# An adaLN block with a bidirectional Mamba and routed attention: the modulation's loads and the first tokens first in the load queue, the first batch's norm ahead of the modulation

### Which function is being tuned?

```python
# x: (8, 1024, 256); c: (8, 256); wmod: (256, 6*256)
mod = (silu(c) @ wmod).reshape(8, 6, 1, 256)
sa, ca, ga, sb, cb, gb = (mod[:, i] for i in range(6))
ga = (2 * (ga >= 0) - 1) * maximum(abs(ga), 0.25)   # gb likewise
h = layernorm(x) * (1 + ca) + sa
# attn: layernorm(h)*g + b, a forward and a backward Mamba (d_inner 512, 16 states), summed onto h
x = x + ga * attn(h)
h = layernorm(x) * (1 + cb) + sb
# ffn: 16 routed experts (cosine gate on normalize(sim_matrix)) give q, k, v; causal attention; experts' output
x = x + gb * ffn(h)
```

### What does the change do?

The loads of `sim`, `cT`, `gates` and `wmod` are issued first, under a semaphore of their own (`mod_weights_in`, 4 transfers of 16), and the first batch's tokens right behind them; the other weights follow. TensorE and ScalarE wait for those four before the modulation, and for all weights later. VectorE does the first batch's statistics before it takes the modulation out of PSUM, and GpSimd does their power before its once-only work on `sim`. The first batch's `p_st`, `p_pw` and the issue of the token load are left out of the prologue.

```diff
+        s_wm = sem("mod_weights_in")
...
-            pairs += [(norm[:], a["norm"]), (simraw, a["sim"]), (cT, a["cT"]), (wmod, a["wmod"]),
-                      (sgate[:], a["gates"].partition_broadcast(P)), (rank[:], a["rank"].partition_broadcast(P))]
+            pairs += [(norm[:], a["norm"]), (rank[:], a["rank"].partition_broadcast(P))]
+
+            for dst, src in ((simraw, a["sim"]), (cT, a["cT"]), (sgate[:], a["gates"].partition_broadcast(P)),
+                             (wmod, a["wmod"])):
+                sp.dma_start(dst, src).then_inc(s_wm, 16)
+            sp.dma_start(bufx[:], a["x"][0:1, :, :].rearrange("a (t p) c -> p (a t) c", p=P)).then_inc(s_x, 16)
             for dst, src in pairs:
                 sp.dma_start(dst, src).then_inc(s_w, 16)
...
-            def x_ld(b, s, k, *_):
+            def x_ld(b, s, k, bk, tn, seg):
                 need(sp, pe_["FO"], done(b - 2, PER["FO"], NT - 1))
                 need(sp, s_base, (b) * 16)
-                sp.dma_start(bufx[:], tokens(a["x"], b)).then_inc(s_x, 16)
+                if seg != "prologue":
+                    sp.dma_start(bufx[:], tokens(a["x"], b)).then_inc(s_x, 16)
                 need(sp, s_pb, done(b - 1, 4, 3))
                 sp.dma_start(modp[:], row(b, 0, 3)).then_inc(s_modp, 16)
...
-            pe.wait_ge(s_w, WEIGHTS[0])
+            pe.wait_ge(s_wm, 64)
...
             pe.wait_ge(s_vc, 9)
+            pe.wait_ge(s_w, WEIGHTS[0])
...
-            act.wait_ge(s_w, WEIGHTS[0])
+            act.wait_ge(s_wm, 64)
             act.wait_ge(s_pc, 2)
             act.activation(cT, cT, ACT.Silu).then_inc(s_ac, 1)
             act.activation(simsq, simraw, ACT.Square).then_inc(s_ac, 1)
             act.activation(sgate[:], sgate[:], ACT.Sigmoid)
             act.preload_act_table_set(EXP_LN)
+            act.wait_ge(s_w, WEIGHTS[0])
...
-            pool.wait_ge(s_ac, 3)
-            for i in range(2):
-                ins = pool.tensor_scalar(aneg[i][:], aneg[i][:], -1.0, None, ALU.mult)
-            ins.then_inc(s_pc, 1)
...
+            p_pw(0)
+            pool.wait_ge(s_vc, 1)
+            pool.tensor_tensor(simrn, simrn, mhalf[:], ALU.pow).then_inc(s_pc, 1)
...
+            pool.wait_ge(s_ac, 3)
+            for i in range(2):
+                ins = pool.tensor_scalar(aneg[i][:], aneg[i][:], -1.0, None, ALU.mult)
+            ins.then_inc(s_pc, 1)
+            pool.wait_ge(s_vc, 9)
+            pool.wait_ge(s_w, WEIGHTS[0])
...
         def _(dve):
+            dve.wait_ge(s_c, 1)
...
+            p_st(0)
             dve.wait_ge(s_pec, 1)
             dve.tensor_copy(simrn, hT[0][:, 0:NE]).then_inc(s_vc, 1)
```

More of the change, by code:

```diff
@@ L1338, in p_pw @@
                 power(mvx, 0, b, s_aggx, s_pwv, s_pw)
+            p_pw(0)
+            pool.wait_ge(s_vc, 1)
+            pool.tensor_tensor(simrn, simrn, mhalf[:], ALU.pow).then_inc(s_pc, 1)
+            pool.wait_ge(s_pc, 3)
+            pool.tensor_scalar(simrn, simrn, 1e12, None, ALU.min).then_inc(s_pc, 1)
+            pool.wait_ge(s_pc, 4)
+            pool.tensor_tensor(simn[:], simraw, simrn.unsqueeze(1).broadcast_to([P, KD, NE]), ALU.mult)\
+                .then_inc(s_pc, 1)
+            pool.wait_ge(s_ac, 3)
[4 more added lines that the diff above has]
+            pool.wait_ge(s_w, WEIGHTS[0])
             def p_pw2(b, s, i, *_):
@@ L1439, in core @@
                     .then_inc(s_in, 1)
-            walk("POOL", pool, {"p_pw": p_pw, "p_pw2": p_pw2, "l_pw": l_pw, "p_h": p_h, "p_base": p_base, "dg": dg, "ad": ad,
+            walk("POOL", pool, {"p_pw": lambda b, s, k, bk, tn, seg: None if seg == "prologue" else p_pw(b), "p_pw2": p_pw2, "l_pw": l_pw, "p_h": p_h, "p_base": p_base, "dg": dg, "ad": ad,
                         "dm": dm, "yo": yo, "l_h": l_h, "l_rn": l_rn, "M": M, "FO": FO}, core, lambda: None)
@@ L1446, in _, with stats, p_st @@
         def _(dve):
+            dve.wait_ge(s_c, 1)
+            def stats(src, mv, b, s_st, s_ag, parts=1, i=0):
+                tiles = range(NT // parts * i, NT // parts * (i + 1))
+                for t in tiles:
+                    ins = dve.bn_stats(stx[:, t, :], src[:, t, :])
+                ins.then_inc(s_st, 1)
+                wait_apart(dve, (s_st, done(b, parts, i)))
+                for t in tiles:
+                    ins = dve.bn_aggr(mv[:, t, :], stx[:, t, :])
+                ins.then_inc(s_ag, 1)
+            def p_st(b, *_):
+                dve.wait_ge(s_x, 16 * (b + 1))
+                stats(bufx, mvx, b, s_stx, s_aggx)
+            p_st(0)
             dve.wait_ge(s_pec, 1)
@@ L1478, in _ @@
             dve.engine_nop().then_inc(s_vc, 1)
[L1480 to L1493, removed]
             def p_st2(b, s, i, *_):
@@ L1663, in core @@
                     read_out(b, r - READ)
-            walk("DVE", dve, {"p_st": p_st, "p_st2": p_st2, "yT": yT, "yo": yo,
+            walk("DVE", dve, {"p_st": lambda b, s, k, bk, tn, seg: None if seg == "prologue" else p_st(b), "p_st2": p_st2, "yT": yT, "yo": yo,
                        "l_st": l_st,
```

### What did one profiled run look like?

One profiled execution on the slowest core, in us unless ns is written; L12 is line 12 of the kernel. 1 busy time (PEld: TensorE's weight loads), 2 busy tenths in 40 slices (PEclk: granted clock), 3 DMA queues, 4 the chain that ended last, 5 costly groups with the idle time before them and its releaser, 6 DMA issues. The chain is left out here.

```text
span 4875.9 us, 72553 instructions
## 1 busy us (share of the span) xinstructions
PE 4251.6 (87%) x22704; PEld 3132.3 (64%) x22704; DVE 4193.7 (86%) x5936; ACT 2956.9 (61%) x5136; POOL 3538.0 (73%) x2993
## 2 busy tenths in 40 slices
PE   4777788998899888998889988999889988899786
PEld 1455456775677656776567756776567765677585
DVE  1888899988999889998899889998899988998941
ACT  3666665667655676566755676556765666656501
POOL 3767877688766897768876788678976688767611
PEclk7888899999999999999999999999999999999887
DMA  2111111111111111111111111111111111111100
GB/s 68 39 38 43 47 51 51 48 52 56 51 45 53 57 47 46 51 51 51 47 53 50 48 48 60 45 55 54 51 42 50 51 53 52 51 49 49 42 29 18
DMA packets 149157, 236.35 MB, mean 48 GB/s; under 512 B 19592, under 2 KB 70792, under 8 KB 147376
## 3 DMA queue, kind: packets, MB, share of 16 engines
q1 hardware_dynamic: 148784, 231.72, 15.2%
HBM read 205.40 MB, written 26.26 MB: 48 GB/s over the span
## 5 line engine op out<-in xcount | busy, mean ns | idle before, releaser
L1438 POOL TENSOR_TENSOR binp<-dub,brow 128x512 f32<-128x512 f32 x2048 | 2576.0, 1275 | 842.5 <-DVE hst L1660 689.1
L1289 ACT ACTIVATE dec<-dtb,aneg 128x512 f32<-128x512 f32 x2048 | 1398.3, 689 | 981.6 <-DVE hst L1660 973.9
L1067 PE MATMUL hT<-ident,hst 128*128 128x128 f32 x8192 | 1282.2, 286 | 355.0 <-DVE acc L1640 312.0
L1067 PEld LDWEIGHTS hT<-ident,hst 128*128 128x128 f32 x8192 | 983.2, 146 | 834.1 <-DVE hst L1660 451.6
L1660 DVE TENSOR_TENSOR_SCAN hst<-dec,carry,binp 128x512 f32<-128x512 f32 x1024 | 1288.1, 1271 | 151.4 <-ACT dec L1289 91.1
L1660 DVE TENSOR_TENSOR_SCAN hst<-dec,binp 128x512 f32<-128x512 f32 x1024 | 1225.9, 1210 | 178.3 <-ACT dec L1289 71.7
L1640 DVE SCALAR_TENSOR_TENSOR acc<-hT,ct,acc 128x512 f32<-128x512 f32 x1536 | 1115.5, 726 | 61.4 <-PE hT L1067 56.9
L1005 PE MATMUL side<-wexp,h2T 128*128 128x192 f32 x3800 | 709.1, 332 | 17.1 <-DVE bufh L1591 13.6
L1005 PEld LDWEIGHTS side<-wexp,h2T 128*128 128x128 f32 x3800 | 622.3, 193 | 51.6 <-DVE bufh L1591 27.8
L894 PE MATMUL side<-upad,cdiag 128*128 128x512 f32 x1024 | 478.5, 597 | 4.1 <-issue 3.1
L1269 ACT ACTIVATE wgt<-hT,ct 128x512 f32<-128x512 f32 x512 | 345.2, 674 | 23.6 <-PE hT L1067 23.1
(11 more groups left out here) (219 smaller groups left out, 4809.7 us busy)
## 6 DMA issues: line engine op xcount, KB each, us to landing
brow<-b_scratch SPq DMA_DIRECT2D x512, 256.0 KB, 3.2
wexp<-in_wqkv SPq DMA_DIRECT2D x64, 384.0 KB, 4.2
hyt<-partial_scratch SPq DMA_DIRECT2D x128, 128.0 KB, 2.9
bufx<-in_x SPq DMA_DIRECT2D x8, 1024.0 KB, 5.7
partial_scratch<-bufx SPq DMA_DIRECT2D x8, 1024.0 KB, 5.8
partial_scratch<-hyt SPq DMA_DIRECT2D x64, 128.0 KB, 1.8
wexp<-in_wo SPq DMA_DIRECT2D x8, 1024.0 KB, 5.9
out<-ft SPq DMA_DIRECT2D x64, 128.0 KB, 1.8
```

What stands on the lines that cost most here:

```text
L1067: mm = pe.transpose(hT[hbank(q)][:, j * P:(j + 1) * P], hst[:, i % 2, j, t * P:(t + 1) * P], ident[:])
L1289: act.activation(dec[r % DRING][:], dtb[:, s % 2, j, :], ACT.Exp, scale=aneg[s // 2][:, j, n:n + 1]).then_inc(s_dec, 1)
L1438: pool.tensor_tensor(binp[:, r % RING, :], dub[:, s % 2, j, :], brow[:, i % BROWS, :], ALU.mult)\
```

### How fast was the old version?

| what | value |
|---|---|
| time, median of 3 runs | 4877.92 us (4876.69 to 4884.95) |
| the profiled execution: its own time, its span | 4878.47 us, 4875.9 us |
| busy share of the span: PE, DVE, POOL, ACT | 87%, 86%, 73%, 61% |
| mean granted TensorE clock, share of full speed | 0.946 |
| granted clock in the stretches 20 to 40, 40 to 60, 60 to 80, 80 to 100 us | 0.75, 0.50, 0.64, 0.96 |
| mean rate of the DMA engines from 5 to 15 us | about 377 GB/s |
| load of `wmod`: issue at 8.33 us, size, issue to landing | 1536 KB, 7.8 us |
| load of the first tokens `bufx`: issue at 34.91 us, size, issue to landing | 1024 KB, 5.4 us |
| first matmul of U, first scan of the first batch | 70.47 us, 120.83 us |

### What happened to the run time?

Run time stayed within half a per cent, down by 0.44%.

The changed kernel takes 4859.03 us (median of 5, 4847.57 to 4866.79) against 4880.62 us of the kernel before (median of 5, 4876.69 to 4884.95). The ratio is 0.9956, 95% interval 0.9939 to 0.9973: 21.5 us less, between 13 and 30 us. The profiled execution of it took 4866.79 us, the longest of its five.

What follows compares the result with a forecast made beforehand. The prediction took the kernel's start as a serial chain in which nearly every engine waits; its two terms together start modulate at 29.6 instead of 48.69 us, so 4878 - 19 = 4859 us, 8 times in 10 between 4853 and 4866 us.

Steps and rivals of the forecast that it cites:

- First term: Prologue: the modulation waits for four loads instead of all; wmod lands at about 8 us, the store at about 22 us.
- Tokens and statistics off the path: Prologue: tokens land at 10 to 11 us, their statistics end before TensorE has finished, so VectorE is hardly late.
- Second term: Behind the modulation's store: token loading, statistics, power and norm leave the path; modp lands at 29.6 us, cdiag ends at 28.3.
- Carried to the end: From first scan through all batches: no slack, so the whole 19 us shift reaches the end, 4859 us.
- The other side: First batches: TensorE's granted clock stays low longer or engines clash, ending about 4890 us; slower by over 0.2%: chance 0.03.

### Why was the prediction right?

The forecast was 4859 us, 19 us or 0.4% less than before; measured were 4859.03 us and, against the runs of the kernel before beside it (median 4880.62 us), 21.5 us less (13 to 30). That the time agrees to a tenth of a microsecond is luck: the forecast started from 4878 us, 2.6 us under those runs, and took off 2.5 us less than was measured, and the interval of the gain is 17 us wide.

**Main cause.** The start of this kernel is one serial chain: land all weights, make the modulation, store it, load the first tokens, take their statistics, power and norm, and modulate. The change takes two pieces out of it. First, the modulation waits only for its own four loads, which stand first in the queue. Second, the norm of the first tokens is done before the modulation comes back from DRAM. GpSimd began to modulate the first tokens at 30.07 us instead of 48.69 us, and the first scan came at 102.06 us instead of 120.83 us, 18.77 us earlier. Each piece alone moved the first scan about half as far: with only the modulation's loads moved ahead 8.37 us, with only the norm moved ahead 8.48 us, and the timed runs gave 11.7 us (7 to 16) and 12.2 us (8 to 16). The two sum to 16.9 us and not to 18.8 us, and most of what lacks is the modulation itself: from ScalarE's start to the store it took 14.9 us in both of these traces, 14.1 us in the kernel before and 14.5 us in the changed one.

**First term, the loads.** It said that wmod would land at about 8 us and the store go out at about 22 us. wmod landed at 9.3 us and the store was issued at 23.84 us, 9 us earlier than before instead of 10.7 us. The landing was 1.3 us later than estimated, and the rest of the delay lies in the modulation, 14.5 us from ScalarE's start to the store where 14.1 us had been read from the kernel before. The estimate allowed wmod 5.9 us from issue to landing, only 0.9 us more for 1536 KB than the 5.0 us of the first load of 1024 KB; it took 7.2 us.

In a run with the same semaphores but the four loads behind the other weights the modulation started at 16.40 us instead of 9.36 us, and the kernel took 14.1 us (9 to 20) less than before, where the changed kernel took 21.0 us less in the same set of runs. So of the 9.4 us by which the modulation starts earlier, the narrower wait alone is worth 2.3 us and the place in the queue 7.0 us. Of the place it is the turn at SyncE that counts: wmod was issued at 9.21 us and not at 2.10 us, and took 7.2 us to land in both. The Trainium skill, on the page "DMA: Bandwidth & Descriptors", section "Two DMAs through the same engine are not ordered", says that the descriptors in one queue of a DMA engine start in order but are pipelined. The trace of the changed kernel agrees: wmod, the tokens and win_f, issued 0.5 us apart, landed at 9.3, 12.3 and 14.5 us. Nor did each load wait for the whole of the one before it: by the rates of the DMA engines (9 GB/s up to 2.5 us, 102 GB/s up to 5 us, 389 GB/s from 5 to 10 us) I estimate about 1.95 MB moved by 9.3 us, and wmod with the three small loads before it is 1.6 MB, so loads behind wmod had a share before it landed.

**Tokens and statistics off the path.** It said that the tokens would land at 10 to 11 us and their statistics end before TensorE had finished the modulation. The tokens landed at 12.3 us, 1.3 to 2.3 us later than estimated, but the statistics ended at 15.8 us and TensorE at 18.1 us, so this step held.

**Second term, what is left behind the store.** It priced two branches that modulate waits for: the load of the modulation's rows (modp) at 2.55 + 5 us behind the store, and the making of cdiag on GpSimd at 2.2 + 4.03 us, and held modp for the last. Here it was wrong in which ends last: modp was issued 2.13 us behind the store and took 3.5 us without the tokens beside it (29.5 us), and cdiag ended at 30.1 us and set the start of modulate. In the second trace of the changed kernel (27.9 and 29.2 us) and in both kernels that kept the norm ahead but not the loads (39.6 and 40.3 us, 36.9 and 37.5 us) cdiag also ended last. The two errors nearly cancelled: the store came 1.8 us later than forecast and the rest was 1.4 us shorter, so modulate began at 30.07 us where 29.6 us had been forecast.

**Carried to the end.** It said that the shift would reach the end whole. In the first trace it did so exactly for two batches (18.77, 18.78, 18.75 us at the first scan, the second and the third batch), and behind that it was 23.3 us at the sixth and 12.2 us in the last. Another execution of the same kernel had 18.59, 20.32 and 23.33 us at the same early marks, then 25.7 and 21.4 us. Steps of that kind belong to the execution: in one stretch two executions of the changed kernel took 23.19 and 26.51 us, with a granted clock of 1.00 (2.4 GHz) in the one and means of 0.63 and 0.69 (a mixture of the levels 2.4 and 1.2 GHz) in two windows of 5 us in the other. The five executions of the changed kernel say the same: spans of 4864.0, 4857.7, 4857.2, 4848.9 and 4845.0 us at mean granted clocks of 0.946, 0.947, 0.948, 0.949 and 0.949. With such a spread one profiled pair could not have given the gain: its spans differ by 11.9 us only (4875.9 - 4864.0).

**The other side**, the way in which the change could have lost time, was a granted clock lower by half a per cent of the span, with an end at about 4890 us. That price does not follow from its own terms: half a per cent of 4876 us is 24 us, which on 4859 us gives 4883 us. The mean clock of the profiled executions was 0.946 in the kernel before and 0.946 and 0.948 in the changed one, and no run came near that time.

What stays open: the timed gains (21.5, and 21.0 us in a second set of runs) lie 2.4 to 2.7 us above the shift of the first scan, and those of the three partial kernels (the loads alone, the norm alone, and both with the loads at their old place in the queue) 3.3, 3.7 and 2.8 us above theirs. All the shifts lie within those intervals, and whether a small gain in the later part is real was not settled; nor was, with one trace of the kernel before, whether the loss of 1.8 to 3.5 us that all changed kernels show against it in the last batch is a step of that one execution.

### What carries over to other kernels?

A once-only part in front of a long kernel is a chain like any other: give each consumer a semaphore for just its own loads, and put those loads first in the queue; here the place was worth 7.0 us and the narrower wait 2.3 us, since SyncE issues a load about every 0.5 us; but the place pays only where the wait is narrow. Whatever does not need the result of a round trip through DRAM (here statistics and norm of the first tokens) goes ahead of it. A shift of the start that a serial pipeline carries on is best read at early marks in the trace, where two executions of the changed kernel agreed to 0.2 us (18.77 and 18.59 us at the first scan), and not from the difference of two spans: the five spans of one kernel here lie up to 19 us apart.

### What did the runs show of the hardware that was not expected?

- In the middle of the kernel, where TensorE's work thins for some microseconds, its granted clock can fall in one execution and not in another of the same kernel; at the stretch compared here it fell in five of the six traces. After a window with 3.40 of 5.00 us busy it fell to a mean of 0.63; after one with 3.59 of 5.00 us busy it stayed at 1.00. The fall cost 3.3 us there (26.51 against 23.19 us).
- The modulation's 12 products of 512 columns lasted 7.3 us in the kernel before, 7.7 and 6.6 us in two executions of the changed one and 7.9 to 8.0 us in the partial kernels, so that the store came between 13.5 and 14.9 us behind the start of the modulation. In each trace the first three to six of the 12 took over 1.0 us each, one took between 0.68 and 0.93 us, and the rest 0.59 us. The Trainium skill, on the page "TensorE: Matmul & The Clock Gate", Part 1, says that how many of the first matmuls run slow differs from run to run of one kernel. The two executions of the changed kernel agree: five of the products took over 1.0 us in the one and three in the other. The granted clock in the profiles reads 1.00 over all 12 in every trace, so no record of the clock shows a lower level for the slow ones.
- With the four loads and the tokens first, an issue behind them took longer: wdt_f's lasted 2.54 us and 2.40 us in the two traces of the changed kernel and 0.42 us before; with the tokens loaded later it lasted 0.43 us. The last weights landed at 23.8 us instead of 18.7 us. With the same order but without the tokens they landed at 20.4 us, so the order took 1.7 us of that and the 1024 KB of tokens 3.4 us. Here it cost nothing on the path: ScalarE's exponentials of aneg began at 23.80 us, and the norm right behind them at 24.10 us ended at 28.1 us, before modulate at 30.07 us.
